# The first group's projection weights on ScalarE's queue, and SyncE's large loads behind them

**Trace summary.** How to read it: one execution, slowest core, us unless ns; L and a number is a source line. 1 busy time by engine, 2 the same in 40 slices (tenths; PEclk the granted TensorE clock), 3 DMA queues, 4 the chain that set the end, 5 groups by cost and what they waited for, 6 DMA issues and landing times.

```text
span 115.8 us, 1975 instructions; the slowest of 8 cores (110.9 to 116.2 us)
## 1 busy us (share of the span) xinstructions
PE 105.2 (91%) x672; PEld 74.1 (64%) x672; DVE 62.9 (54%) x173; ACT 55.7 (48%) x125; POOL 45.7 (39%) x55
## 2 busy tenths in 40 slices
PE   6498999999997997995999899998999999999981
PEld 2265666764654974233766466675459989999971
DVE  0623565356662103853998791202345985798781
ACT  4324322276664101133359879321148778899700
POOL 6806800024349930039999999900000510000000
PEclk9999999999999855599999999998599999999999
DMA  3789999400000023000220000000000000000001
GB/s 79 131 249 306 332 251 269 164 3 6 0 3 3 6 54 127 0 3 0 62 119 0 0 6 0 0 0 0 6 0 0 0 0 8 0 0 0 0 0 45
DMA packets 3481, 6.46 MB, mean 56 GB/s; under 512 B 640, under 2 KB 2064, under 8 KB 3472
## 3 DMA queue, kind: packets, MB, share of 16 engines
q1 hardware_dynamic: 3184, 6.24, 18.4%
q10 hardware_dynamic: 288, 0.10, 0.3%
HBM read 6.21 MB, written 0.13 MB: 55 GB/s over the span
## 4 chain that ended last, share of the span: by engine, by line
PE 71%; DVE 13%; ACT 6%; issue 4%; DMA 3%; SPq 0%; DVEq 0%; ACTq 0%
PE bank L799 8%; PE bank L950 7%; PE bank L1092 6%; PE bank L827 5%; PE bank L1050 5%; PE bank L873 4%; PE bank L936 4%; PE bank L875 4%; PE bank L830 4%; DMA wmod<-in_L_wmod 3%; PE bank L855 3%; PE bank L889 3%; PE bank L908 3%; PE bank L886 2%; PE bank L1014 2%
## 5 line engine op out<-in xcount | busy, mean ns | idle before, releaser
L429 ACT ACTIVATE probs<-bank 128x384 f32<-128x384 f32 (+1 forms) x32 | 16.3, 542 | 13.0 <-PE bank L886 7.4
L799 PE MATMUL bank<-warm 128*128 128x512 bf16 (+3 forms) x62 | 20.9, 444 | 1.2 <-DVE warm L521 1.1
L317 POOL TENSOR_TENSOR W_low<-W,W_high 128x1024 fp32r<-128x1024 f32 x7 | 16.5, 2355 | 0.6
L315 POOL TENSOR_TENSOR W_high<-W,one 128x1024 fp32r<-128x1024 f32 x7 | 13.3, 1897 | 4.2 <-DMA W<-in_experts 4.2
L492 ACT ACTIVATE probs<-bank,cols 128x256 f32<-128x256 f32 x32 | 13.4, 467 | 2.2 <-PE bank L1050 1.8
L799 PEld LDWEIGHTS bank<-warm 128*128 128x128 bf16 x62 | 7.2, 127 | 8.0 <-issue 2.2
L595 DVE TENSOR_REDUCE block_peak<-bank 128x3 f32<-128x384 f32 x16 | 8.4, 554 | 6.9 <-PE bank L873 6.8
L724 DVE TENSOR_TENSOR k_stack<-probs,q_stack 128x512 fp32r<-128x512 f32 x14 | 10.0, 720 | 3.4 <-ACT q_stack L499 3.2
L599 DVE TENSOR_REDUCE peak<-bank 128x2 fp32r<-128x512 f32 x16 | 10.4, 685 | 1.2 <-PE bank L875 1.0
L337 POOL TENSOR_SCALAR_AFFINE_SELECT probs<-probs 128x256 f32<-128x256 f32 x12 | 4.7, 420 | 14.3 <-ACT probs L429 14.3
L630 DVE RECIPROCAL y_inv<-bank 128x8 f32<-128x8 f32 x8 | 1.6, 206 | 14.5 <-PE bank L950 10.5
(11 more groups left out here) (159 smaller groups left out, 214.7 us busy)
## 6 DMA issues: line engine op xcount, KB each, us to landing
W<-in_experts SPq DMA_DIRECT2D x7, 512.0 KB, 7.6
w_qk<-in_w_qk SPq DMA_DIRECT2D x1, 512.0 KB, 9.3
W_first<-in_experts SPq DMA_DIRECT2D x1, 512.0 KB, 10.2
w_qk<-in_w_qk SPq DMA_DIRECT2D x1, 384.0 KB, 5.4
wmod<-in_L_wmod SPq DMA_DIRECT2D x1, 256.0 KB, 7.0
rows_bc<-in_rows SPq DMA_DIRECT2D x1, 132.0 KB, 6.4
x_in<-in_x SPq DMA_DIRECT2D x1, 128.0 KB, 2.5
wmod<-in_L_wmod SPq DMA_DIRECT2D x1, 128.0 KB, 3.6
```

Source lines behind the costliest of these rows:

```text
L315: pool.tensor_tensor(W_parts[0][:, e - 1, :], landed, one[:, 0:1].to_broadcast([P, WIDE]), ALU.mult).then_inc(w_high, 1)
L317: pool.tensor_tensor(W_parts[1][:, e - 1, :], landed, W_parts[0][:, e - 1, :], ALU.subtract).then_inc(w_low, 1)
L429: act.activation(p[:, 0:width], col_bank[n % 2][:, 0:width], ACT.Exp, scale=SCALE).then_inc(cols_free, 1)
L799: pe.matmul(ps[:, 0:P * m], warm[:, :], warm[:, None, :].to_broadcast([P, m, P]), start=True, stop=True)
```

**Starting point.**

| | us |
|---|---|
| time, median of 3 runs | 118.5 (118.39 to 120.64) |
| profiled execution, span of its slowest core (core 3) | 116.2 |
| spans of the 8 cores in it | 110.9 to 116.2 |
| TensorE busy in the page's span of 115.8 | 105.2 (91%) |
| VectorE, ScalarE, GpSimd busy | 62.9, 55.7, 45.7 |
| SyncE issues on core 3: x, wmod (first part), first group's weights | 0.81, 1.30, 1.80 |
| SyncE issues on core 3: w_v, other groups' weights, expert 1, rest of wmod | 2.26, 2.73, 3.20, 3.68 |
| ScalarE issues on core 3: cols | 0.82 |

**Computes.**

```python
mod = (_silu(L0_c) @ L0_wmod).reshape(L0_c.shape[0], 6, 1, -1)
sa, ca, ga, sb, cb, gb = (mod[:, i] for i in range(6))
...
h = _layernorm(x) * (1 + ca) + sa
x = x + ga * _L0_attn_ref(h, Wq, bq, Wk, bk, Wv, bv, Wo, bo)   # causal
h = _layernorm(x) * (1 + cb) + sb
x = x + gb * _L0_ffn_ref(h, ...)
# inside _L0_attn_ref and, without the mask, inside _L0_ffn_ref
q, k, v = h @ Wq + bq, h @ Wk + bk, h @ Wv + bv
y = softmax(q k^T / sqrt(8)) v;  out = y @ Wo + bo
# the rest of _L0_ffn_ref
hid = relu(einsum('td,edf->etf', h, W1) + b1)      # 8 experts, 128 -> 512
out_e = einsum('etf,efd->etd', hid, W2) + b2
return x + einsum('etd,te->td', out_e, top2_weights(h @ gate_w + gate_b))
```

**Patch.** The load of the first group's query and key weights goes from SyncE to ScalarE, where it is issued right behind `cols`. SyncE issues x, the first part of wmod and w_v, and then waits for that load to have landed before it issues anything else. All else is as before.

```diff
             sp.dma_start(x_in[:, :, :], x_v).then_inc(x_landed, 16)
             sp.dma_start(wmod[:, 0:2 * C], io["L0_wmod"][:, 0:2 * C]).then_inc(wmod_in[0], 16)
-            sp.dma_start(w_qk[0][:, 0, :, :], io["w_qk0"][:, 0, :, :]).then_inc(w_qk_landed[0], 16)
             sp.dma_start(w_v[0][:, :], io["L0_attn_Wv"]).then_inc(w_v_landed[0], 16)
+
+            sp.wait_ge(w_qk_landed[0], 16)
             sp.dma_start(w_qk[0][:, 1:, :, :], io["w_qk0"][:, 1:, :, :]).then_inc(w_qk_landed[2], 16)
             sp.dma_start(W[:, 0, :], io["experts"][1]).then_inc(W_landed[1], 16)
             sp.dma_start(wmod[:, 2 * C:6 * C], io["L0_wmod"][:, 2 * C:6 * C]).then_inc(wmod_in[1], 16)
...
             act.dma_start(cols[:, :], io["cols"]).then_inc(cols_in, 16)
+            act.dma_start(w_qk[0][:, 0, :, :], io["w_qk0"][:, 0, :, :]).then_inc(w_qk_landed[0], 16)
             act.preload_act_table_set("natural_log_exp_and_others")
```

**Forecast.** TensorE was taken to bound the kernel, so only the opening could gain: wmod landing earlier gave -0.3 us, nothing else on the path got shorter, so 118.5 us became 118.2 us, range 117.0 to 119.4 us.

**Effect.** Slower: a run takes 2.2% more time than it did.

The changed kernel took 121.1 us (median of 5 runs, 120.46 to 124.76), the kernel before 118.5 us (median of 5, 117.78 to 121.41). The ratio is 1.022, with a 95% interval of 1.016 to 1.028. The ratio leaves disturbed runs out, the medians count every run. The mean span over all cores and runs scatters less and is given beside the times from here on: 113.7 us for the changed kernel in these five runs.

The account below looks back on a forecast made before the run.

Parts of the forecast that it names:

- the delay of expert 1: GpSimd's split: expert 1 lands some 2 us later than 10.35 us; next work comes only at 24.5 us, so off the path.
- The gain in the opening: First matmul on real data: wmod lands before silu_col, saving at most 0.47 us, by estimate 0.3 us; first projection moves along.
- The weights themselves: First group's query and key weights, on ScalarE's queue: should land at about 4.5 us.
- the first projection did not lack its weights: Opening before the change: weights landed at 7.3 us, hT was done at 7.36 us, so weights alone cost no wait.
- the second projection never waited for the other groups' weights: Second projection: weights issued at about 5 us land at 11.3 us or sooner, wanted at 12.41 us.
- TensorE waited for no later load: After the opening: the later loads are wanted far later still, so their delay costs nothing.
- The path to a slower kernel: First weights land at 7 us, the rest at 13.3 us, 0.9 us after the second projection wants them: 119.4 us.

**Why the prediction was wrong.**

It forecast 118.2 us, 0.3 us less than before, with 91% on no change beyond 2%. The kernel became 2.2% slower (interval 1.6 to 2.8%).

**The main cause.** The prediction took the delay of expert 1 to be off the path, because GpSimd had some 10 us to spare before its next work. That step failed. The size of the delay was right: some 2 us forecast, 2.2 us measured (GpSimd starts on expert 1 at 12.23 instead of 10.07 us in the mean of the cores). GpSimd itself had the time, but its split of expert 1 now lay on a VectorE operation that TensorE needs: the join of the first group's score peaks, 0.16 us before, took 0.64 to 2.15 us on six of eight cores, and ended each time where GpSimd's 2.35 us operation ended (18.02 against 17.99 us on one core). TensorE waited up to 1.31 us for it. The Trainium skill, page "SBUF — State Buffer", section "Who interferes with whom", says that a VectorE instruction with two SBUF inputs contends with a GpSimd instruction that reads SBUF, and that the one that comes second is blocked until the other has ended. The join has two SBUF inputs, the split reads SBUF, and the traces agree: in eight profiled executions of these kernels, on all 30 cores where the join began while the low part ran, it ended 0.03 to 0.04 us after it, and on the 34 others it took 0.16 us.

The loss came again when both kernels were measured on another occasion, 119.6 us against 117.4 us. Five variants show the cause; with each time stands the mean span of all cores in all runs, which scatters less. With SyncE's large loads held back, and the weights left on SyncE, the kernel took 120.8 us (mean span 113.9) against 117.9 us (111.9) for the kernel before on that chip, with an opening as early as before. With the weights moved to ScalarE's queue and nothing held back it took 118.7 us (113.1). With the whole change, but the low part of the split held until after the join, it took 118.4 us (112.4). With the loads of the kernel before and only the low part put onto the join, a join held for 0.83 to 1.18 us gave 119.5 us (113.8; the ratio of the times, 1.008 with 0.998 to 1.018, does not settle that one alone), and a join held for 1.39 to 2.10 us gave 125.3 us (116.7) against 117.4 us (111.8), a ratio of 1.074 (1.055 to 1.093). So a held join costs time by itself. How much of the change's own loss is the join, and how much the late opening, is less sharp: the two variants with a late opening and a free join lie 0.4 and 1.1 us above the kernel before by mean span, with a scatter of 0.6 to 0.7 us on each, where the change lies about 2 us above it.

**How 1.3 us of waiting become more.** Of the 64 cores in the profiled executions of all these kernels, 53 had TensorE's clock risen to the upper level, 2.4 GHz, by 16 us; on the other 11 it rose after 25 us. Of the 53, those with a free join have a mean span of 111.6 us, those with a join of 1.5 to 2.3 us one of 117.3 us, that is 5.7 us more, for a wait of 0.7 to 1.4 us. The rest is TensorE's clock: after that first rise, the former spent 16.0 us at the lower level, 1.2 GHz, in the mean, the latter 27.0 us. At half speed 11 us are 5.5 us of lost work by estimate, if TensorE bounds all of it. On core 1, which took 118.2 us with the change and 111.1 us before, TensorE was busy for 5.2 us more with as many instructions and idle for 1.9 us more. It was busy there for 4.75 of 6 us around the wait (5.99 us before), and the granted clock of the next six us was 0.71 instead of 1.00; on a core where only GpSimd's operation had been moved, and the join was held for 2.09 us, it was 0.50. The later falls then come at other places too: the slowest core of the changed kernel, 123.0 us, spent the time from about 68 to 92 us at half clock, and so did the slowest one with the longer held join, 124.4 us, from about 69 us. That the wait comes first and the clock falls after it is shown by the runs in which only GpSimd's operation was moved. Why the late falls strike one core and not its neighbour is not settled. A fall that begins between 16.8 and 20.5 us stands on 9 of the 12 cores with a join of 1.5 to 2.3 us, on 5 of the 15 with 0.6 to 1.2 us and on 7 of the 26 with a free one, so the wait makes it likelier rather than being its only source.

**The gain in the opening: wrong in sign.** The prediction let wmod land before silu_col, the other input of the first matmul on real data, and save 0.3 us, since 3 MB of other transfers were out of the way. Taking them away bought nothing: with the large loads held back and the weights left on SyncE, that matmul waited for silu_col on every core and started at 5.05 us in the mean, as before. And with the change the first group's weights, which had stood behind wmod in one queue, now ran beside it in another. wmod took 2.9 to 4.6 us from issue to landing, 2.3 to 3.9 us before, and the first projection started at 7.82 instead of 7.23 us in the mean of the cores. With the weights on ScalarE's queue and nothing held back it was 8.17 us, and the kernel 0.8 us slower by the medians, 1.1 us by the mean spans, neither clear of the scatter. The Trainium skill, page "DMA: Bandwidth & Descriptors", section "Queues, rings and completion order", says that each DMA engine takes turns between the queues that have work for it. By that rule the weights take bandwidth from a wmod issued at nearly the same time, and the longer landing times above agree. The weights themselves landed 3.2 to 4.8 us after their issue at 1.28 us, at 4.5 to 6.1 us, where the prediction had about 4.5 us; so the hold ended later than forecast on most cores, and expert 1 was issued at 4.90 to 6.45 us.

**What held:** before the change the first projection did not lack its weights on the profiled core (on one other TensorE waited 0.32 us for them); the second projection never waited for the other groups' weights, since alone at the head of the queue they took 3.0 to 5.3 us instead of 5.4 to 6.4; and TensorE waited for no later load.

**The path to a slower kernel** that the prediction named, the second projection waiting for late weights, was not the one that came. Its 119.4 us is 1.7 us below what was measured.

**What to carry to other kernels.**

Slack of an engine is not only the time to its own next instruction. When a transfer is delayed, look at where the work it releases will lie, and at what VectorE and GpSimd then do at once: here a GpSimd operation of 2.35 us that reads SBUF held a VectorE one of 0.16 us with two SBUF inputs for up to 2.25 us. Nor did a small load gain from a second queue: wmod kept its lead over the weights while they stood behind it in one queue (2.3 to 3.9 us to land), and lost it when they ran beside it (2.9 to 4.6 us).

**What the runs showed of the hardware that was not expected.**

- The page's clock row shows nines in the opening, but the opening does not run at the upper level. In the kernel before, the first pair of matmuls of the second projection took 1.06 us on some cores and 0.59 us on others, though the page's row has full clock there. The time at which the matmuls become short differs from core to core in one and the same execution, from about 10 to 26 us in the kernel before, though TensorE is busy nearly without a gap from 7.5 us; the three cores where it came last had the longest spans of that execution, 115.6 to 116.2 us against 110.9 to 113.0 us.
- The clock fell after six us in which TensorE was busy for 4.75 us, with no single wait above 1.31 us.
- The slowest of eight cores scatters by more than the effect looked for: 115.0 to 122.6 us for one kernel on one chip. The mean span of all cores told the kernels apart better: 111.8 and 111.9 us before, 113.7 and 113.9 us with the change, 113.8 us with the join held for about 1 us on every core, 116.7 us with it held for 1.39 to 2.10 us.
